# Expert outputs added on TensorE, last batch normed on VectorE, residuals on GpSimd, semaphores cleared in ranges

## What was changed

A phase remembers its semaphores' numbers, and each run of neighbouring numbers is cleared by one instruction. In the state space phase TensorE adds a slot's two expert outputs into a PSUM bank by two matmuls with the identity, and VectorE scales from there; the turned powers have two banks instead of four. The last batch is normed by VectorE alone. GpSimd does the residuals of slots 0 to 4 (the last two of them after the recursion), and VectorE those of slots 5 to 7. ScalarE's order changes: a batch's turned powers are copied after its norm and ahead of its evicted transposes, and not for the last batch.

Hunks that only turn ExitStack() into Phase() are left out.

```diff
@@ -43,13 +43,39 @@
...
 
+class Phase(ExitStack):
+
+    def __init__(self):
+        super().__init__()
+        self.held = []
+
+
+def clear_held(nc, phase, beside_attention):
+    clearers = (nc.sync, nc.gpsimd) if beside_attention else (nc.sync, nc.vector, nc.scalar, nc.tensor, nc.gpsimd)
+    first = None
+    ends = []
+    for n in sorted(phase.held):
+        if first is None:
+            first, last = n, n
+        elif n == last + 1:
+            last = n
+        else:
+            ends.append(range(first, last + 1))
+            first, last = n, n
+    if first is not None:
+        ends.append(range(first, last + 1))
+    for k, numbers in enumerate(ends):
+        clearers[k % len(clearers)].sem_clear(numbers)
+    phase.held.clear()
+
+
 def semaphore_of(nc, phase, name, beside_attention=False):
...
     s = phase.enter_context(nc.semaphore(name))
-    clearers = (nc.sync, nc.gpsimd) if beside_attention else (nc.sync, nc.gpsimd, nc.vector, nc.scalar, nc.tensor)
-    phase.callback(clearers[s.num % len(clearers)].sem_clear, s)
+    phase.held.append(s.num)
+    phase.callback(clear_held, nc, phase, beside_attention)
     return s
@@ -2284,13 +2310,22 @@
...
 
-    def combine(dve, s):
+    outputs_summed = sem("outputs_summed")
+    halves = lambda s: gat[s].rearrange("p (j k c) -> p k j c", k=2, c=C)
+
+    def add_outputs(pe, s, out):
+        pe.wait_ge(got[s], 16)
+
+        after(pe, x_done, s - 1)
+        for k in range(2):
+            ins = nc.tensor.matmul(out.rearrange("p (j c) -> p j c", j=4), w.ident[:], halves(s)[:, k], start=k == 0, stop=k == 1)
+        ins.then_inc(outputs_summed, 1)
+
+    def combine(dve, s, both):
         v = nc.vector
-        dve.wait_ge(got[s], 16)
-        pair = gat[s].rearrange("p (j k c) -> p j k c", k=2, c=C)
-        a0, a1 = pair[:, :, 0, :], pair[:, :, 1, :]
-        link(v.tensor_tensor(a0, a0, a1, ALU.add))
-        link(v.tensor_tensor(a0, a0, w.gate[:, 1, s // 2:s // 2 + 1, :].to_broadcast([P, 4, C]), ALU.mult))
+        dve.wait_ge(outputs_summed, s + 1)
+        a0 = halves(s)[:, 0]
+        link(v.tensor_tensor(a0, both.rearrange("p (j c) -> p j c", j=4), w.gate[:, 1, s // 2:s // 2 + 1, :].to_broadcast([P, 4, C]), ALU.mult))
         xs = w.x[:, 4 * s:4 * s + 4, :]
@@ -2300,7 +2335,7 @@
...
     made.load, made.combine, made.statistics, made.x_done, made.var_done = load, combine, statistics, x_done, var_done
-    made.powers = powers
+    made.powers, made.add_outputs = powers, add_outputs
     return made
@@ -2684,9 +2719,13 @@
...
 
+        EARLY, ON_POOL = 3, 5
         i_step, r_step = sem("i_step"), sem("r_step4")
-        pool_normed = sem("pool_normed")
-        TURNED = [0, 7, 9, 12, 2 * NI]
+        pool_normed, last_normed = sem("pool_normed"), sem("last_normed")
+        TURNED = [0, 6, 10, 14, 2 * NI]
+        turn_bank = lambda k: bank[:, 4 + k % 2, :]
+        sum_bank = lambda s: bank[:, 6 + s % 2, :]
+        modr_set, x_added = sem("modr_set"), sem("x_added")
         tr_done, hT_done, u_ps, u_out = (sem("str_done"), sem("shT_done"), sem("u_ps"), sem("u_out"))
@@ -2733,6 +2772,7 @@
...
                     dve.wait_ge(tr_done, s + 1)
+                    dve.wait_ge(modr_set, 1)
                     hs = h[:, 4 * s:4 * s + 4, :]
@@ -2748,23 +2788,26 @@
...
 
-                combine(dve, 0)
-                combine(dve, 1)
+                combine(dve, 0, sum_bank(0))
+                combine(dve, 1, sum_bank(1))
                 statistics(dve, 0)
...
                     if b + 1 < NB:
-                        combine(dve, 2 * b + 2)
+                        combine(dve, 2 * b + 2, sum_bank(2 * b + 2))
                     shifts(b)
                     if b + 1 < NB:
-                        combine(dve, 2 * b + 3)
+                        combine(dve, 2 * b + 3, sum_bank(2 * b + 3))
                         statistics(dve, b + 1)
+                dve.wait_ge(shifted, NB)
+                for t in range((NB - 1) * TPB, NB * TPB):
+                    ins = v.tensor_scalar(h[:, t, :], w.x[:, t, :], w.rstd[:, t:t + 1], shift[:, t:t + 1], ALU.mult, ALU.add)
+                    if t % 4 == 3:
+                        ins.then_inc(last_normed, 1)
                 link(v.tensor_tensor(w.moda[:, 0], w.moda[:, 0], m.outb[:].rearrange("p (o c) -> p o c", o=1).to_broadcast([P, NB, C]), ALU.add))
                 v.tensor_tensor(w.moda[:, 0], w.moda[:, 0], w.gate[:, 2], ALU.mult)
-                link(v.tensor_tensor(w.moda[:, 1], w.moda[:, 1], w.gate[:, 2], ALU.mult))
+                v.tensor_tensor(w.moda[:, 1], w.moda[:, 1], w.gate[:, 2], ALU.mult).then_inc(modr_set, 1)
                 for n in range(NI):
                     states_out(n)
-                    if n % 2 == 1:
-                        residual(n // 2)
                 dve.wait_ge(s_out, NI)
@@ -2793,9 +2836,7 @@
...
                                            op1=ALU.subtract).then_inc(hc_done, 1)
-                for s in range(NI // 2):
-                    into_x(s)
-                for s in range(NI // 2, 2 * NB):
+                for s in range(ON_POOL, 2 * NB):
                     residual(s)
@@ -2803,13 +2844,23 @@
...
             def _(pool):
-                for b in range(NB):
+                for b in range(NB - 1):
                     pool.wait_ge(shifted, b + 1)
-                    if b == NB - 1:
-                        pool.wait_ge(x_done, 2 * NB)
                     for t in range(b * TPB + 4, (b + 1) * TPB):
...
                     ins.then_inc(pool_normed, 1)
+
+                r_link = Chain(pool, x_added)
+                pool.wait_ge(modr_set, 1)
+                for s in range(ON_POOL):
+                    b = s // 2
+                    if s == EARLY:
+                        pool.wait_ge(hc_done, 4)
+                    pool.wait_ge(tr_done, s + 1)
+                    hs, xs = h[:, 4 * s:4 * s + 4, :], w.x[:, 4 * s:4 * s + 4, :]
+                    r_link(nc.gpsimd.tensor_tensor(hs, hs, w.moda[:, 1, b:b + 1, :].to_broadcast([P, 4, C]), ALU.mult))
+                    r_link(nc.gpsimd.tensor_tensor(hs, hs, w.moda[:, 0, b:b + 1, :].to_broadcast([P, 4, C]), ALU.add))
+                    r_link(nc.gpsimd.tensor_tensor(xs, xs, hs, ALU.add))
 
@@ -2821,8 +2872,6 @@
...
                     act.wait_ge(shifted, b + 1)
-                    if b == NB - 1:
-                        act.wait_ge(x_done, 2 * NB)
                     for t in range(b * TPB, b * TPB + 4):
@@ -2845,17 +2894,19 @@
...
                         act.wait_ge(turn_ps, k + 1)
-                        nc.scalar.copy(vr[:, n, a].rearrange("p g l -> p (g l)"), bank[:, 4 + k % 4, :]).then_inc(turn_out, 1)
+                        nc.scalar.copy(vr[:, n, a].rearrange("p g l -> p (g l)"), turn_bank(k)).then_inc(turn_out, 1)
 
...
 
+                turned(TURNED[0], TURNED[1])
                 for b in range(NB):
-                    turned(TURNED[b], TURNED[b + 1])
                     root(b)
-                    norm(b)
+                    if b + 1 < NB:
+                        norm(b)
+                        turned(TURNED[b + 1], TURNED[b + 2])
                     if b > 0:
@@ -2869,7 +2920,10 @@
...
                 def transpose(s):
-                    pe.wait_ge(*((norm_done, s // 2 + 1), (pool_normed, s // 2 + 1))[s % 2])
+                    if s < 2 * NB - 2:
+                        pe.wait_ge(*((norm_done, s // 2 + 1), (pool_normed, s // 2 + 1))[s % 2])
+                    else:
+                        pe.wait_ge(last_normed, s - 2 * NB + 3)
                     after(pe, hT_done, s - 1)
@@ -2892,9 +2946,9 @@
...
                         n, a = divmod(k, 2)
-                        after(pe, turn_out, k - 3)
+                        after(pe, turn_out, k - 1)
                         for g in range(GI):
-                            ins = nc.tensor.transpose(bank[:, 4 + k % 4, g * P:(g + 1) * P], powr[:, a, n * GI + g, 0:P], m.ident[:])
+                            ins = nc.tensor.transpose(turn_bank(k)[:, g * P:(g + 1) * P], powr[:, a, n * GI + g, 0:P], m.ident[:])
                         ins.then_inc(turn_ps, 1)
@@ -2929,8 +2983,16 @@
...
 
+                add_outputs = lambda s: w.first.add_outputs(pe, s, sum_bank(s))
+                for s in range(2):
+                    add_outputs(s)
                 turn(TURNED[0], TURNED[1])
+                for s in range(2, 4):
+                    add_outputs(s)
                 for b in range(NB):
+                    if b + 2 < NB:
+                        add_outputs(2 * b + 4)
+                        add_outputs(2 * b + 5)
                     transpose(2 * b)
```

More of the change, by code:

```diff
@@ L110, in front_phase @@
 def front_phase(nc, w, d, m):
-    with ExitStack() as ctx:
+    with Phase() as ctx:
         sb = lambda n, s, t=F32: ctx.enter_context(nc.sbuf_tensor(n, s, t))
@@ L3073, in program @@
             w.first_experts.append((w.h[0][:, 24 + 3 * e:27 + 3 * e, 0:C], flat_v[:, at:at + 176]))
-        operands = ExitStack()
```

(5 more changed lines are left out.)

## The program it belongs to

```python
x = x + gb * _L0_ffn_ref(h, ...)                 # top 2 of 8 experts and a shared expert
h = _layernorm(x) * (1 + ca) + sa
x = x + ga * _L1_attn_ref(h, ...)
# _L1_attn_ref:
x_in = x @ in_W.T + in_b
u = jnp.swapaxes(x_in, 1, 2)
K = jnp.exp(dtA[:, :, None] * jnp.arange(Lseq))
k = 2.0 * jnp.einsum('hn,hnl->hl', Ceff, K).real
y = jnp.fft.irfft(jnp.fft.rfft(u, n=n) * jnp.fft.rfft(k, n=n), n=n)[..., :Lseq]
y = _gelu(y + u * D_skip[:, None])
z = jnp.einsum('oh,bhl->bol', glu_W, y) + glu_b[None, :, None]
a, g = jnp.split(z, 2, axis=1)
out = jnp.swapaxes(a * jax.nn.sigmoid(g), 1, 2) @ out_W.T + out_b
return out + x
```

## The kernel as it stood

| | |
|---|---|
| Median of 3 runs | 1142.08 us (1141.66 to 1142.87) |
| Profiled execution's span | 1137.1 us |
| TensorE matmul busy | 949.5 us (84%) |
| VectorE busy | 823.2 us (72%) |
| ScalarE busy | 700.7 us (62%) |
| GpSimd busy | 456.7 us (40%) |
| State space phase, first to last work | 777.2 to 867.4 us |
| In 777 to 818 us: TensorE, VectorE, ScalarE, GpSimd busy | 33.0, 30.0, 29.8, 12.0 us |
| In 818 to 832 us: TensorE, VectorE busy | 8.2, 9.6 us |
| Granted TensorE clock in 777 to 818 us | 0.91 |

### Profiler output for the unedited kernel

One profiled execution on the slowest core, in us unless ns is written; L12 is line 12 of the kernel. 1 busy time (PEld: TensorE's weight loads), 2 busy tenths in 40 slices (PEclk: granted clock), 3 DMA queues, 4 the chain that ended last, 5 costly groups with the idle time before them and its releaser, 6 DMA issues. The chain is left out here.

```text
span 1137.1 us, 26886 instructions
## 1 busy us (share of the span) xinstructions
PE 949.5 (84%) x9021; PEld 616.3 (54%) x9021; DVE 823.2 (72%) x2067; ACT 700.7 (62%) x1463; POOL 456.7 (40%) x531
## 2 busy tenths in 40 slices
PE   4675699999999999998778899974867768999993
PEld 2242233344344343343455687874655557999991
DVE  5888889999999998987666555556585865644444
ACT  4685277777788787776464566664602646666660
POOL 5807121223322112221657755561200176775441
PEclk9886599999999999998788999996968766999997
DMA  7235212111111100000212322639065233342216
GB/s 215 79 113 185 93 31 73 41 39 40 54 50 47 42 30 30 2 21 20 73 57 60 90 80 72 194 91 298 2 151 167 65 97 100 82 107 72 64 54 228
DMA packets 102430, 96.90 MB, mean 85 GB/s; under 512 B 15181, under 2 KB 85672, under 8 KB 102296
## 3 DMA queue, kind: packets, MB, share of 16 engines
q1 hardware_dynamic: 88120, 75.16, 22.9%
q0 software_dynamic: 8640, 17.84, 4.6%
q10 hardware_dynamic: 5536, 2.18, 0.7%
HBM read 60.05 MB, written 34.82 MB: 83 GB/s over the span
## 5 line engine op out<-in xcount | busy, mean ns | idle before, releaser
L570 DVE TENSOR_REDUCE part<-sps 128x2 f32<-128x1024 f32 (+2 forms) x307 | 327.6, 1114 | 27.3 <-PE sps L558 15.3
L1122 ACT ACTIVATE prob<-tpa 128x1024 f32<-128x1024 f32 (+1 forms) x208 | 192.8, 927 | 51.0 <-PE tpa L1068 49.1
L917 POOL TENSOR_SCALAR_AFFINE_SELECT prob<-prob 128x512 f32<-128x512 f32 x128 | 81.3, 647 | 314.8 <-ACT prob L1122 314.8
L2038 POOL DMA_INDIRECT yk<-yo,place x142 | 144.8, 1020 | 106.8 <-ACT yo L2067 88.2
L1088 PE MATMUL ops<-prob,vs 128*32 128x512 f32 (+3 forms) x1536 | 159.1, 502 | 0.3 <-POOL prob L917 0.3
L664 POOL DMA_INDIRECT xg<-pair,slot x128 | 125.8, 983 | 81.3 <-DVE slot L1649 43.1
L1122 ACT ACTIVATE prob<-tpb 128x512 f32<-128x512 f32 (+1 forms) x224 | 126.8, 566 | 38.7 <-PE tpb L1068 38.6
L551 PE MATMUL sps<-pair 48*128 48x512 bf16 (+2 forms) x734 | 132.7, 338 | 12.6 <-DVE part L570 8.0
L2157 PE MATMUL banks<-xT,y 128*128 128x128 f32 x852 | 109.3, 279 | 1.7 <-issue 0.6
L2095 DVE COPY place<-xt 128x1 uint32<-128x1 uint32 x142 | 21.7, 153 | 116.7 <-ACT esg L2061 77.7
L2157 PEld LDWEIGHTS banks<-xT,y 128*128 128x128 f32 x852 | 103.2, 196 | 2.8 <-issue 2.0
(11 more groups left out here) (417 smaller groups left out, 1864.4 us busy)
## 6 DMA issues: line engine op xcount, KB each, us to landing
xt<-xg SPq DMA_DIRECT2D x142, 65.0 KB, 1.9
qk<-term SPq DMA_DIRECT2D x24, 256.0 KB, 2.5
pair<-qk SPq DMA_DIRECT2D x64, 96.0 KB
arena<-kpad SPq DMA_DIRECT2D x6, 1024.0 KB, 11.9
powers<-powr SPq DMA_DIRECT2D x8, 516.0 KB, 5.5
pair<-powers SPq DMA_DIRECT2D x8, 516.0 KB
pair<-qk SPq DMA_DIRECT2D x64, 64.0 KB
pair<-yk SPq DMA_DIRECT2D x8, 512.0 KB, 6.9
```

The source lines that it names most:

```text
L570: return nc.vector.tensor_reduce(to, src, AX.X, ALU.max, negate=True)
L917: nc.gpsimd.affine_select(out=blk, in_=blk, pattern=[[0, HQ], [1, P]], compare_op=ALU.is_ge, fill=0.0, base=0, channel_multiplier=-1).then ...
L1122: nc.scalar.activation(prob[:, at:at + len(units), 0:n], slot_of(t, m)[:, :, 0:n], ACT.Exp, scale=float(HD) ** -0.5).then_inc(exp_done, 1)
L2038: nc.gpsimd.indirect_dma_start(out=d.yk, out_offset=bass.IndirectOffsetOnAxis(ap=place[:, u:u + 1], axis=0), in_=yo[u][:], in_offset=None) ...
```

## A guess before measuring

ScalarE's in-order queue was taken to set the state space pace, with VectorE also at the limit. Terms: +13 (late states) - 6 (states) - 4 (clears) = +3 us, 2.4 kept; forecast 1144.5 us, range 1136 to 1152.

## On the chip

The kernel now needs 0.63% more time.

| | before | after |
|---|---|---|
| Median | 1141.66 us (9 runs, 1138.34 to 1142.87) | 1147.89 us (9 runs, 1143.28 to 1154.20) |
| Ratio, 95% interval | | 1.0063, 1.0043 to 1.0083 |
| Span of the profiled execution | 1137.1 us | 1145.9 us |

The changed kernel is 0.63% slower by the ratio, about 7 us (the two medians differ by 6.2). (The profiled execution of before lay near the low end of its times, that of after in the middle, so their spans differ by a little more, 8.8 us.)

The account below looks back on a forecast made before the run.

Parts of the forecast that it names:

- The serial round: State space rows: root, norm, transposes, turns, input copies, evictions run serially per batch; three rounds 34 us instead of 23.3.
- The other way out: State space rounds: TensorE and ScalarE overlap better, states start only 5 us later, about 1137 us; faster was given 0.30.
- the last batch's quicker norm: End of the state space rounds: counted in the states' start about 13 us later, with no size of its own.
- TensorE as the taker of VectorE's work: State space combines: eight sums add about 14 us to TensorE, busy 33 of 41 us, and stand ahead of transposes.
- Six microseconds back in the states: State matmuls: with residuals moved from VectorE to GpSimd, the states need about 6 us instead of 11.9, returning 6.
- Clears, 4 us in all: SyncE's queue at five boundaries: fewer semaphore clears return an estimated 4 us.
- 13 us late: State space phase: longer rounds, first sums at low clock and the last batch's quicker norm start the states 13 us later.

## Looking back

### Why the prediction was right, and where it was not

**The outcome.** The forecast was slower by 2.4 us, 1144.5 within 1136 to 1152; the kernel took 1147.89 us, 0.63% more than before. The main cause is the state space phase, 109.55 us instead of 93.80, and in it two things: ScalarE copies the turned powers of the state matrix ahead of its evicted transposes, and TensorE adds the expert outputs. With ScalarE's old order and VectorE's additions both put back in the changed kernel the phase took 94.30 us and the kernel 1132.86 us, 15 less. With the order alone put back it took 100.56 and 1142.33, with the additions alone put back 103.81 and 1142.57. So, in the phase, the order costs 103.81 - 94.30 = 9.5 us and the sums cost 100.56 - 94.30 = 6.3, together 15.8, beside the 15.25 that both cost at once. By the times the order alone costs 9.9 us and the sums alone 9.1, together 19, beside 15.2 for both at once. The phases are single traces, which differ by 2.7 us for the changed kernel (109.55, and 106.84 with single clears), and each difference of times is known to about 4 us. So that both cost much is shown; how they share the loss, and whether they add up, is not.

**The serial round: right.** The forecast said that ScalarE would wait for turns that TensorE does only after the transposes, that three rounds from root to root would take 34 us instead of 23.3, and that the states would start about 13 us later. The rounds took 34.78 us instead of 23.53 (34.26 with single clears); from the phase's first load the states start at 56.9 us instead of 41.2, 15.7 later. ScalarE did no more work than before (34.5 us in the phase, 35.8 before); it stood idle for 14.5 us in all, up to 5.77 at once, in front of the copies of turned powers. With no sums on TensorE at all the rounds still took 33.74 us, so the order alone makes them. The other way out, that the two engines overlap better and the states start only 5 us later, did not come. Three details were off: VectorE was said to fill its rounds before the change as ScalarE did, but in the last of them it waited 2.25 us for the root, so ScalarE's queue set the pace there alone; GpSimd's norm was taken at 2.98 us and took 2.2; and the last batch's quicker norm (2.14 us on VectorE, 3.07 before on GpSimd) gave nothing, as it was through at 820.50 and TensorE came to its transposes only at 821.56: from the last root to the states it took 10.53 us instead of 9.72.

**TensorE as the taker of VectorE's work: right in direction.** It was argued that 14 us of matmuls go to an engine that was busy for 33 of 41 us. With the order put back, the sums on TensorE still lengthened the time to the first root from 7.32 to 11.72 us, and the rounds from 25.33 to 27.62. The larger part is the start: the first two sums took 6.18 us at granted clocks of 0.50 and, on average, 0.74, beside 3.5 for the next two at 1.00, and VectorE had nothing to do until they were there. VectorE's addition, which they replace, takes 0.69 us a slot.

**Six microseconds back in the states: wrong.** The forecast read the gaps between TensorE's bursts of small matmuls as waits for VectorE, which added residuals between its copies of the states, and took about 6 us for the states without them. With the residuals gone from there the states took 13.31 us instead of 11.89; in the kernel before with nothing but the residuals moved, 13.35. Over the traces of all kernels, with the residuals here or there, it was 11.9 to 13.4. The gaps have no releaser in the trace; each burst between two of them has 128 matmul records and 128 weight loads; and in the changed kernel the DMA view shows one instruction load of about 16 KB near the end of each burst, 2.3 to 2.9 us before the next one starts. So VectorE waited for TensorE and not the other way round: in the kernel before it had already stood idle before its copies for about 1 us at three places. And most likely the states wait for their own instructions, 3.4 to 4.2 us for each such block. The Trainium skill (Runtime: NRT & Kernel Launch, Instruction fetch mechanics) says that instructions are refilled in 16 KiB blocks of 256, which is the 128 and 128 of these bursts; it also calls the cost of crossing a block mostly hidden. Here the trace disagrees: in the traces of these three kernels 1.8 to 2.5 us of idle time stand at each crossing, and 256 of these small instructions are done in 1.3 to 1.9 us. That the load is the cause of the gaps is read from this coincidence; no run changed the number of instructions, so it is not shown.

**Clears, 4 us in all: too small.** Semaphores cleared in ranges, and not one by one, were said to return 4 us. With the ranges alone the kernel before became 8.4 us faster (0.9926, 0.9900 to 0.9951); with single clears put back the changed kernel became 5.5 us slower, to 1152.87 us. The traces locate only 2.8 of it: 0.45 us ahead of the phase, 0.64 behind it and 1.7 at the end of the program. Where the rest lies stays open. In the profiled executions the stretch from layer 0's first expert weights to the last load of expert outputs took 213.0 to 219.0 us, 216.8 to 219.0 with single clears and 213.0 to 218.3 with ranges, so single traces can't place it.

**The sum.** Forecast: 13 us late, 6 back, 4 for the clears, 3 in all, of which 2.4 were kept. Measured: 15.7 late, no 6 back but 1.4 more, 1.4 less behind the local matrices (half of it clears), and 5.5 to 8.4 for the clears everywhere. That sums to 8 to 11 us, with the phase taken from one execution of each kernel; the times say 7.2, with 4.9 to 9.5 as interval. Two misses lie on one side, 7 us too hopeful in the states and 3 us too little in the late start; the clears lie on the other, 1.5 to 4 us too little given back. So the direction came from a step that was right, the serial round. That the size came out only 3.4 us above the forecast, inside the range, is in part luck: the largest term on the giving side was wrong, and the clears, which had been taken too small, paid for some of it.

### What to carry to other kernels

Before work goes to another engine, ask at which place in that engine's queue it lands, and who stands behind it: here copies moved a few calls up in ScalarE's queue, ahead of work that did not need it, cost 9.5 us of the phase with not one instruction added. A gap in one engine beside another engine's work is not by itself a wait for it: look whether a releaser is named, whether the other engine is itself idle first, and whether the gaps come after a constant number of instructions. And clears of semaphores at phase ends are worth gathering: some 280 instructions fewer made the kernel 5.5 to 8.4 us faster.

### What the runs showed of the hardware

- Bursts of small matmuls (128x32 moving and stationary) came in blocks of 128 records and 128 weight loads at 3.4 to 4.2 us a block, with 1.3 to 1.9 us of work in it.
- VectorE's and GpSimd's operations with two tensors in SBUF slowed each other down: from 0.69 to 1.64 us on VectorE and from 1.27 to 1.60 us on GpSimd for 128x512 float32. Beside GpSimd's norms, which read one tensor, VectorE's operations with two took 0.69 to 0.83 us. The Trainium skill (SBUF — State Buffer, Who interferes with whom) has this rule for a VectorE instruction with two SBUF inputs beside a GpSimd instruction that reads SBUF; the trace agrees for the residuals, and shows that the pair together did one operation of each in about 1.65 us, little less than the 0.69 + 1.27 = 1.96 of one after the other. VectorE's tail of residuals in the changed kernel grew by 5.9 us of it (six operations, about 1 us more each). No run shows what this cost: VectorE was through at 879.17, 2 us after TensorE, while the DMA engines were still at work past 879.5 and the next phase began at 880.83.
- GpSimd normed a 128x128 tile in 0.55 us (2.17 to 2.24 for four) where VectorE's products of the gate read PSUM, and in 0.75 (2.98 for four) where VectorE worked on SBUF alone, in the kernel before and again, 2.97, with the sums back on VectorE and the old order.
